# Decoder layer: weight split of the token values in pieces, scores ahead of the token values, first transposes ahead of the next scores

**Profile.** How to read it: one execution, slowest core, us unless ns; L and a number is a source line. 1 busy time by engine, 2 the same in 40 slices (tenths; PEclk the granted TensorE clock), 3 DMA queues, 4 the chain that set the end, 5 groups by cost and what they waited for, 6 DMA issues and landing times.

```text
span 202.5 us, 4608 instructions
## 1 busy us (share of the span) xinstructions
PE 192.2 (95%) x1626; PEld 151.8 (75%) x1626; DVE 156.7 (77%) x414; ACT 137.2 (68%) x318; POOL 96.5 (48%) x145
## 2 busy tenths in 40 slices
PE   7999999899999898988999999899989999999995
PEld 7878887677877676755666666576668799999994
DVE  2569998669768885879999999999973876357744
ACT  2399968688668687299989999788977232552220
POOL 7579307778476677607739992003300017500430
DMA  6980405802553015589743300000000000000001
GB/s 170 377 217 6 155 2 191 280 0 50 73 76 43 0 40 123 64 98 109 78 119 88 71 2 3 2 0 3 0 0 3 5 0 0 3 0 13 3 1 38
DMA packets 13301, 12.69 MB, mean 63 GB/s; under 512 B 1072, under 2 KB 11312, under 8 KB 13280
## 3 DMA queue, kind: packets, MB, share of 16 engines
q1 hardware_dynamic: 12176, 11.15, 25.9%
q10 hardware_dynamic: 1008, 1.06, 1.6%
q0 software_dynamic: 96, 0.20, 0.7%
HBM read 10.96 MB, written 1.44 MB: 61 GB/s over the span
## 4 chain that ended last, share of the span: by engine, by line
PE 78%; DVE 11%; ACT 5%; issue 3%; POOL 1%; DVEq 0%; POOLq 0%
PE ps L992 13%; PE ps L951 11%; PE ps L1016 8%; PE ps L877 7%; PE ps L928 6%; PE ps L893 6%; PE ps L761 6%; PE ps L910 5%; PE ps L849 4%; PE ps L733 3%; PE ps L774 3%; DVE low L1212 3%; DVE q_t L1222 3%; ACT q_t L670 2%; ACT prob L636 2%
## 5 line engine op out<-in xcount | busy, mean ns | idle before, releaser
L1222 DVE CUSTOM_DVE_ANT_0 q_t<-ps,mask_add 128x512 f32<-128x512 f32 x64 | 41.4, 684 | 3.4 <-PE ps L910 2.1
L510 POOL TENSOR_TENSOR prob<-prob,rec 128x512 f32<-128x512 f32 x32 | 32.6, 1045 | 21.9 <-DVE rec L1281 21.9
L636 ACT ACTIVATE prob<-ps,low 128x256 f32<-128x256 f32 x64 | 29.5, 484 | 7.0 <-DVE low L1212 7.0
L670 ACT ACTIVATE q_t<-q_t,low 128x512 f32<-128x512 f32 x44 | 29.3, 716 | 3.7 <-DVE low L1222 3.4
L951 PEld LDWEIGHTS ps<-ident,q_t 128*128 128x128 f32 x176 | 19.5, 141 | 8.8 <-ACT q_t L670 2.9
L549 POOL TENSOR_TENSOR place_k<-place_k 128x256 f32<-128x256 f32 x10 | 7.3, 734 | 38.8 <-DVE place_k L1247 38.8
L951 PE MATMUL ps<-ident,q_t 128*128 128x128 f32 x176 | 23.9, 276 | 1.9 <-ACT place_k L714 0.8
L1212 DVE TENSOR_REDUCE low<-ps 128x2 f32<-128x512 f32 x32 | 20.4, 683 | 5.8 <-PE ps L849 5.8
L656 ACT ACTIVATE q_t<-ps 128x512 f32<-128x512 f32 x18 | 10.6, 598 | 21.2 <-PE ps L992 21.1
L1268 DVE TENSOR_TENSOR q_t<-q_t,ps 128x512 f32<-128x512 f32 x18 | 12.2, 684 | 11.4 <-PE ps L992 7.0
L893 PE MATMUL ps<-ident,prob 128*128 128x128 f32 x128 | 17.2, 277 | 2.1 <-DVE prob_t L1285 1.4
(11 more groups left out here) (184 smaller groups left out, 468.5 us busy)
## 6 DMA issues: line engine op xcount, KB each, us to landing
k_stack<-k_dram SPq DMA_DIRECT2D x18, 128.0 KB
wg<-in_L_ffn_w_gate SPq DMA_DIRECT2D x1, 1024.0 KB, 5.7
wu<-in_L_ffn_w_up SPq DMA_DIRECT2D x1, 1024.0 KB, 8.0
q_stack<-q_dram SPq DMA_DIRECT2D x6, 144.0 KB
k_dram<-prob SPq DMA_DIRECT2D x1, 768.0 KB, 3.6
w_in<-in_L_attn_Wq ACTq DMA_DIRECT2D x2, 256.0 KB, 5.7
context<-in_ctx SPq DMA_DIRECT2D x1, 512.0 KB, 6.2
w_in<-in_L_attn_Wv SPq DMA_DIRECT2D x1, 512.0 KB, 8.1
```

Source lines behind the costliest of these rows:

```text
L510: nc.gpsimd.tensor_tensor(pr, pr, rec1[:, s % 2, r, :].unsqueeze(2).to_broadcast([P, C, S]), ALU.mult).then_inc(s_norm1, 1)
L636: e = nc.scalar.activation(prob1[:, s % 3, r, c * S:(c + 1) * S], ps[:, 2 * (s % 2) + r, c * S:(c + 1) * S], ACT.Exp, bias=low1[:, s % 2, ...
L670: nc.scalar.activation(prob2[n % 3][:, c, :], score2[n % 2][:, c, :], ACT.Exp, bias=low2[:, n % 2, c:c + 1], scale=-1.0).then_inc(s_exp2, 1)
L1222: nc.vector.tensor_tensor_reduce(out=score2[n % 2][:, c, :], in0=ps[:, 2 * (n % 2) + c, :], in1=mask_add[:, c, :], scale=1.0, scalar=3e38, ...
```

**Starting point.**

| what | value |
|---|---|
| time, median of 3 runs | 204.2 us (203.9 to 204.35) |
| the profiled execution's own time | 204.34 us |
| its span | 202.5 us |
| TensorE busy | 192.2 us, 95% |
| VectorE busy | 156.7 us, 77% |
| ScalarE busy | 137.2 us, 68% |
| GpSimd busy | 96.5 us, 48% |
| transposes of one pair, L893 x8 | 1.02 us in the chain |
| values of one pair, L877 x8 | 1.01 to 1.08 us in the chain |
| copy of a token-value tile by ScalarE, L663 | 0.59 us |
| cycle g = 4, scores of pairs 4 and 5 to those of 6 and 7 | 37.84 to 44.62 us, TensorE busy 6.67 us |

**Computes.**

```python
def _L0_attn_ref(x, Wq, bq, Wk, bk, Wv, bv, Wo, bo):
    h = NUM_HEADS
    q = _split_heads(x @ Wq + bq, h)
    k = _split_heads(x @ Wk + bk, h)
    v = _split_heads(x @ Wv + bv, h)
    scale = 1.0 / jnp.sqrt(jnp.float32(ATTN_DIM))
    pattern = jnp.einsum('bhid,bhjd->bhij', k, q) * scale
    prob = jax.nn.softmax(pattern, axis=-2)
    out = jnp.einsum('bhis,bhid->bhsd', prob, v)
    b, _, s, dv = out.shape
    concat = out.transpose(0, 2, 1, 3).reshape(b, s, h * dv)
    return concat @ Wo + bo
...
x = x + _L0_attn_ref(_layernorm(x, axis=-1), ...)
x = x + _L0_xattn_ref(_layernorm(x, axis=-1), ctx_1024, ctx_1024, mask_1x1xSxS2_ik1, ...)
x = x + _L0_ffn_ref(_layernorm(x, axis=-1), ...)
```

**Patch.** Four things are changed in the start of the self-attention, from the weight split to the second cycle.

- GpSimd splits the token-value weights in four pieces of 256 columns, not in one of 1024. The signal still comes after the last.
- TensorE computes the scores of pairs 0 and 1 ahead of all eight tiles of token values. ScalarE and VectorE copy the token-value tiles among the exponentials and minima of pairs 0 and 1.
- In cycle g = 2 TensorE transposes the probabilities of pair 0 ahead of the scores of pairs 2 and 3, and the copies of these transposed tiles come first on VectorE and ScalarE.
- In cycle g = 2 VectorE copies the transposed tiles of pair 1 ahead of the reciprocals of pair 2.

```diff
             pool.wait_ge(d_wv1, 16)
-            split(wv1, [wv1_parts[:, i, :] for i in range(2)]).then_inc(s_vparts, 1)
+            for i in range(NE // C):
+                cols = slice(i * FF, (i + 1) * FF)
+                ins = split(wv1[:, cols], [wv1_parts[:, j, cols] for j in range(2)])
+            ins.then_inc(s_vparts, 1)
...
             for g in range(LAST_G + 2):
                 n = g - N_SELF
-                if g == 0:
-                    values_evac(0, 0)
-                    values_evac(0, 1)
                 if cycle(g):
...
                     elif g < N_SELF:
+                        if g == 2:
+                            probs_evac(0, 1)
                         exp1(g, (0,))
-                        if g >= 2:
+                        if g == 0:
+                            values_evac(0, 0)
+                        if g > 2:
                             probs_evac(g - 2, 1)
                         exp1(g, (1,))
+                        if g == 0:
+                            values_evac(0, 1)
                     else:
                         probs_evac(g - 2, 1)
...
             for g in range(LAST_G + 1):
                 n = g - N_SELF
-                if g == 0:
-
-                    values_of_tokens(0, 0, NC_ - 1)
+                if g == 2:
+                    turn1(0)
                 if cycle(g) and g < N_SELF:
                     scores1(g)
                     scores1(g + 1)
                 if 1 <= n + 1 < N_CROSS:
                     scores2(n + 1)
                 if g == 0:
-                    values_of_tokens(0, NC_ - 1, NC_)
+                    values_of_tokens(0, 0, NC_)
                     values_of_tokens(1, 0, NC_)
-                if cycle(g) and g >= 2:
+                if cycle(g) and g > 2:
                     turn1(g - 2)
...
             dve.wait_ge(s_const, 1 + NE)
             for g in range(LAST_G + 1):
                 n = g - N_SELF
-                if g == 0:
-                    values_evac(0, 0)
+                if g == 2:
+                    probs_evac(0, 0)
                 if cycle(g) and g < N_SELF:
                     for r in range(2):
                         low_scores1(g, r)
-                    if g == 2:
-                        probs_evac(g - 2, 0)
+                    if g == 0:
+                        values_evac(0, 0)
                     low_scores1(g + 1, 0)
                     if g > 2:
                         probs_evac(g - 2, 0)
                     low_scores1(g + 1, 1)
                     if g == 0:
                         values_evac(0, 1)
-                    layernorm = ("residual", 0, 0) in BETWEEN.get(g - 1, ())
-                    if not layernorm:
+                    copies_first = g == 2 or ("residual", 0, 0) in BETWEEN.get(g - 1, ())
+                    if not copies_first:
                         reciprocals1(g)
                     if g == 0:
                         values_evac(1, 0)
                     if g >= 2:
                         probs_evac(g - 1, 0)
                         probs_evac(g - 1, 1)
-                    if layernorm:
+                    if copies_first:
                         reciprocals1(g)
```

**Forecast.** TensorE was taken as nearly full, its next step hanging on VectorE's copies for pair 1. A 0.9 us gain at the start is given back, these copies end at 37.65 against 36.62: +1.0 us, 205.2 us, range 203.8 to 206.0.

**After the run.** The edit cost 0.7% of the run time.

The changed kernel takes 205.62 us (median of 6 runs, 205.01 to 206.18) against 204.27 us before (now the median of 6 runs too): ratio 1.007, 95% interval 1.0048 to 1.0091. It is slower by about 1.4 us.

What follows compares the result with a forecast made beforehand.

Steps and rivals of the forecast that it cites:

- the new order of the second cycle gives back more than the start gains: Cycle g = 2: transposes first delay the scores of pairs 2 and 3, VectorE's copies end 37.65 against 36.62; +1.0 us.
- nothing is won back: After the values of pair 1, at the TensorE-bound cadence of 6.78 us a cycle: minus nothing later.
- four pieces free VectorE 0.9 us earlier: Weight split at the start: VectorE's last low part should end near 25.25 and not 26.16.
- The token values: TensorE after the projections (23.8): scores of pairs 0 and 1 until 25.4, then 24 token-value matmuls until 30.85.
- The last value copy: On VectorE ahead of pair 0's transposes: follows the last reciprocals and ends near 31.75.
- The wait of TensorE: Ahead of pair 0's transposes TensorE stands 0.9 us for VectorE's last value copy.
- Minima and copies: VectorE in cycle g = 2: four minima and two copies at 0.64 us each, from 33.8 until 37.65.
- The transposes: Pair 0 on TensorE: 1.02 us, ending at 32.85, where the scores of pairs 2 and 3 start.
- the exponentials of the kernel before: ScalarE, pairs 0 and 1: end at 31.06 before, and near 30.7 with the change.
- The strongest case for faster: Last value copy and division done when TensorE reaches the transposes, minima start by 32.3: 203.7 us; faster chance 0.22.

Runs made afterwards that it cites:

- all six kernels: Before 204.27 us; four pieces alone 204.28; pieces and first cycle 204.25; pieces and second cycle 205.47; the whole change 205.62; both cycles, one piece 206.61.
- both cycles, one piece: The changed kernel with the weight split back in one piece of 1024 columns, both cycles still changed: 206.61 us, ratio 1.0113 to the kernel before.

**Why the prediction was right.**

**The main cause.** The prediction was that the new order of the second cycle gives back more than the start gains: 1.0 us slower. The kernel became 1.35 us slower, and it loses its time there. In the second cycle the transposes of pair 0 now stand ahead of the scores of pairs 2 and 3 on TensorE. With the second cycle alone put back in its old order the kernel took 204.25 us, 1.0003 of the time before (0.9986 to 1.0019), against 205.62 us with the whole change. With the second cycle's order and the pieces but the old first cycle it took 205.47 us, against 204.28 us with the pieces alone. The profiles agree: between the last projection and the scores of pairs 4 and 5 TensorE stands 1.00 us in the kernel before and 1.13 us with the second cycle put back, but 2.11 us with the whole change and 2.24 us with the first cycle put back.

**How it costs.** When the token values end at 30.82, the transposes can't start, since VectorE still has to copy the last tile of token values out of their bank: TensorE stands 0.86 us and then transposes for 1.07 us. The scores, which run in that time when they come first, begin 2.43 us later than before, counted from the end of the projections (9.63 against 7.20 us; the other 0.50 us arises ahead of the transposes). VectorE needs those scores for its minima and idles meanwhile (0.81 us for the first transposes and 0.64 us for the scores). Then it has four minima and two copies in one row, and TensorE stands 1.12 us for them ahead of the values of pair 1. The new order saves VectorE 0.96 us between its first minimum and its last copy (33.69 to 37.36 is 3.67 us, 31.98 to 36.61 was 4.63 us), because one copy of pair 0 is done ahead and the reciprocals behind. 2.37 us of later minima less 0.96 us is 1.41 us, and the median is 1.35 us higher.

**Why it stays lost.** The prediction said that nothing is won back once the cycles in which TensorE is full begin (6.78 us each, with 6.67 us of TensorE's work before and after). From the scores of cycle g = 4 to the end all six kernels take 164.7 or 164.8 us. This held.

**The gain ahead of it.** The prediction said that four pieces free VectorE 0.9 us earlier and that TensorE's projections don't end sooner. The last low part came 0.80 us earlier against the last projection (1.58 us behind it, not 2.38), and a weight piece on VectorE took at most 0.88 us where one had taken 2.88 us. It is worth 1.0 us to the changed kernel: with the weights split in one piece again that kernel took 206.61 us. The pieces alone change nothing (204.28 us), since the first scores then wait for token values on TensorE and not for VectorE. The Trainium skill, page "SBUF — State Buffer", section "Who interferes with whom", says that a VectorE instruction with two inputs in SBUF contends with a GpSimd instruction that reads SBUF, and that the order of issue decides who is blocked. The trace agrees: VectorE's first piece began at 12.03, ahead of GpSimd's subtract of 2.71 us (12.36 to 15.07), and was done by 12.74; the second began at 12.74, behind it, took 2.88 us and ended 0.55 us after it. Both inputs of the pieces lie in SBUF.

**Steps that missed, within the sum.**

- The token values were to end 7.07 us after the projections and did so after 7.70, the largest miss. The scores of pairs 0 and 1 took 2.00 us and not 1.61: those of pair 1 need the bank that VectorE's low part of 23.24 to 23.99 empties, so that TensorE runs dry between the two pairs and starts again at 24.14. And the 24 matmuls took 5.70 us, where the prediction spread the 0.227 us each of the first nine over all; the other fifteen of the kernel before had taken 3.6 us, or 0.24 us each.
- The last value copy was said to follow the last reciprocals, which in turn wait for the exponentials. The reciprocals were done at 30.31, and the copy waited 0.53 us more for TensorE's last tile of token values. The wait of TensorE came out as said (0.86 us for 0.9) by luck: it is not the distance between two engines' lists but the copy itself (0.70 us) with 0.16 us around it.
- Minima and copies were put at 3.85 us and took 3.67.
- Two slips in the arithmetic weigh little. The transposes were to begin at 31.75 and to take 1.02 us, which ends at 32.77 and not at 32.85. And the exponentials of the kernel before were said to end at 31.06, where the last of their sums is written at 31.23.

Together the terms missed by 0.4 us (0.63 us too little for the token values, 0.18 us too much for minima and copies, the rest under 0.1 us each): +1.4 us measured, +1.0 forecast.

**The strongest case for faster** was that copy and division are done when TensorE reaches the transposes. The division was: that of the first head of pair 0 began at 29.38, took 1.04 us and was done 0.40 us ahead of TensorE. The copy wasn't, and with this order it couldn't be: the last tile of token values lies in the bank of the first transposes and is TensorE's last work before them, so that VectorE can't begin the copy before TensorE is there. It ended at 31.53, 0.71 us after TensorE had come. With the old first cycle it ended 31.27 and TensorE stood 1.11 us. So the case that the prediction named for its chance of 0.22 was ruled out by the kernel's own order.

**What stays open.** With the second cycle put back, the new order of the first cycle lengthens the stretch by 0.40 us in the profile (14.46 against 14.06 us), but the time of that kernel is 1.0003 of before with an upper bound of 1.0019, which is 0.4 us. Whether it costs 0.4 us or nothing is not settled, and so the second cycle's order costs 1.0 us (profiles) or 1.4 us (times) on top of the new first cycle; on top of the old one it is 1.2 us by both. The second cycle was put back only as a whole. That the transposes ahead of the scores cost, and not the copies put first or the reciprocals put behind, is read from the waits and was not run by itself.

**What to carry to other kernels.**

Work that is put first because its result is wanted early must also be ready early. Look up what it waits for (here the copy that empties its PSUM bank, 0.71 us too late) at the moment at which the engine will reach it, since everything behind it on that engine inherits the wait, and the next engine inherits it again. Work that overwrites a bank can't follow without a gap on the work that fills it last, where its contents have to be copied out in between: here the gap was 0.86 us, one copy and its signals. Cutting a long GpSimd instruction next to a VectorE one with two SBUF inputs freed VectorE 0.8 us earlier here, but it paid only where VectorE's backlog was what the next stage waited for: 0 us in one order and 1.0 us in the other.

**What the runs showed of the hardware.**

Cutting GpSimd's split in four did not spare it the encounter. Its subtract of 256 columns takes 0.73 to 0.74 us alone and 1.06 us in the one piece that overlapped VectorE's weight pieces, and its cast 0.86 us instead of 0.40. VectorE's two pieces take 1.29 us where they meet nothing (at 7.31 in the kernel before). With GpSimd's four pieces beside them they took between 1.50 us (the changed kernel) and 2.05 us (the pieces alone), so VectorE paid 0.2 to 0.8 us, against 2.3 us beside the one long subtract.

The start is not the same from execution to execution. The 34 records of warm-up matmuls took 6.8 us in the profile before and 6.1 us after, with the same instructions and a granted clock of 1.00 in both, the 2.4 GHz level; these rows don't show the reason. The projections ended at 22.93 to 23.84 us in the six profiles. In one of them (both cycles, one piece) TensorE stood 0.62 us for the load of the cross-attention's key weights. That is why the stretch behind the projections is compared here beside the times.
